# A projected sequence kept as a half-precision part and its rest, and a recurrence's input products in three half-precision passes

## The edit

The copy of the projected sequence out of PSUM becomes half-precision; VectorE subtracts it from the PSUM value and stores the difference as a second half-precision array. Both go to DRAM and come back, as two arrays in place of one. The weights `wbc` and `wtok` are scaled by 1024 and split in the same way at the start, and each input product is made of three half-precision products in the same accumulator (high weight with high and low sequence, low weight with high sequence). The scale is taken back where the results are read. The two values per position for the time step are put together by an addition once an image.

```diff
-        s_t = nc.dram_tensor("s_spill", (B, NS, LP), F32, kind="Internal").ap()
-
-        s_win = bass.AP(s_t.tensor, 0, [[NS * LP, B], [1, DC], [LP, DM], [1, LP - DC]])
+        s_t = nc.dram_tensor("s_spill", (2, B, NS, LP), F16, kind="Internal").ap()
+
+        s_win = [bass.AP(s_t.tensor, h * B * NS * LP, [[NS * LP, B], [1, DC], [LP, DM], [1, LP - DC]]) for h in range(2)]
...
+        wtok_h = sb("wtok_h", [P, 2, 2, P], F16)
+        wbc_h = sb("wbc_h", [P, 2, 2, P], F16)
...
-        s_sb = [wk([P, T // 2])[0:DS + NS, :] for k in range(2)]
-
-
-        s4 = [[wk([P, T]) for d in "fb"] for k in range(2)]
+        s_sb = [wk([P, 2, T // 2], F16)[0:DS + NS] for k in range(2)]
+
+
+        s4 = [[wk([P, 2, T], F16) for d in "fb"] for k in range(2)]
...
+        dtc_h = wk([P, 2, 2, P], F16)
...
-                sp.dma_start(s4[g.slot][0][:], s_win[g.b, :, :, bass.ds(g.i * T, T)]).then_inc(s4_loaded[g.slot], 16)
-                sp.dma_start(s4[g.slot][1][:], s_win[g.b, :, :, bass.ds(g.i * -T + ((NT - 1) * T + PAD), T)]).then_inc(s4_loaded[g.slot], 16)
+                for d, first in enumerate((g.i * T, g.i * -T + ((NT - 1) * T + PAD))):
+                    for h in range(2):
+                        sp.dma_start(s4[g.slot][d][:, h, :], s_win[h][g.b, :, :, bass.ds(first, T)]).then_inc(s4_loaded[g.slot], 16)
...
+                    sp.wait_ge(sl_done, u.count())
+                    sp.sem_inc(passed, 1)
                     for k in range(2):
-                        sp.dma_start(s_t[u.b, :, bass.ds(u.i * T + (PAD + k * T // 2), T // 2)], s_sb[u.slot][k * DS:k * DS + NS, :]).then_inc(s_stored[u.slot], 16)
+                        for h in range(2):
+                            sp.dma_start(s_t[h, u.b, :, bass.ds(u.i * T + (PAD + k * T // 2), T // 2)], s_sb[u.slot][k * DS:k * DS + NS, h, :]).then_inc(s_stored[u.slot], 16)
...
-                sp.wait_ge(padded, 32)
-                sp.dma_start(dtc[:], s_t[b, DM:NS, PAD:PAD + L].rearrange("r (c t) -> c r t", t=P)).then_inc(dt_loaded, 16)
+                sp.wait_ge(padded, 64)
+                for h in range(2):
+                    sp.dma_start(dtc_h[:, h], s_t[h, b, DM:NS, PAD:PAD + L].rearrange("r (c t) -> c r t", t=P)).then_inc(dt_loaded, 16)
...
-                    act.wait_ge(s_stored[u.slot], u.back(2).dma(2))
-                    act.activation(s_sb[u.slot][:], misc_bank[0:DS + NS, 0:T // 2], ACT.Copy).then_inc(s_done, 1)
+                    act.wait_ge(s_stored[u.slot], u.back(2).dma(4))
+                    act.activation(s_sb[u.slot][:, 0, :], misc_bank[0:DS + NS, 0:T // 2], ACT.Copy).then_inc(s_done, 1)
...
-                act.activation(Bs[:], pb[0][:], ACT.Silu, bias=cbB[:, 0:1]).then_inc(bs_done, 1)
+                act.activation(Bs[:], pb[0][:], ACT.Silu, bias=cbB[:, 0:1], scale=1.0 / WSCALE).then_inc(bs_done, 1)
...
+            for w, w_h in ((wtok, wtok_h), (wbc, wbc_h)):
+                link(dve.tensor_scalar(w[:], w[:], WSCALE, None, ALU.mult))
+                link(dve.tensor_copy(w_h[:, 0], w[:]))
+                link(dve.tensor_tensor(w_h[:, 1], w[:], w_h[:, 0], ALU.subtract))
...
+            def rest_of_s(t):
+                u = t.on(4)
+                if u:
+                    dve.wait_ge(s_done, u.count())
+                    dve.tensor_tensor(s_sb[u.slot][:, 1, :], misc_bank[0:DS + NS, 0:T // 2], s_sb[u.slot][:, 0, :], ALU.subtract).then_inc(sl_done, 1)
...
+                dve.wait_ge(dt_loaded, b * 32 + 32)
+                dve.wait_ge(dtT_done, b + 1)
+                dve.tensor_tensor(dtc[:], dtc_h[:, 0], dtc_h[:, 1], ALU.add).then_inc(dt_added, 1)
...
-                dve.tensor_tensor(xv[:], xz[:, :, :, 0, :], cbx[:].unsqueeze(1).to_broadcast([P, M, 2, DI]), ALU.add).then_inc(xv_done, 1)
+                dve.scalar_tensor_tensor(xv[:], xz[:, :, :, 0, :], 1.0 / WSCALE, cbx[:].unsqueeze(1).to_broadcast([P, M, 2, DI]), ALU.mult, ALU.add).then_inc(xv_done, 1)
...
+                if t:
+                    rest_of_s(t)
                 if g:
                     sums(g)
...
                     pe.wait_ge(x1_done, u.count())
-                    pe.wait_ge(s_done, t.at(5).count())
+                    pe.wait_ge(sl_done, t.at(5).count())
...
-                pe.wait_ge(s4_loaded[g.slot], g.dma(2))
+                pe.wait_ge(s4_loaded[g.slot], g.dma(4))
                 pe.wait_ge(t2_done, g.back(1).count(2))
                 pe.wait_ge(t1_done, g.back(1).count())
+                passes = ((0, 0), (0, 1), (1, 0))
                 for k in range(2):
-                    for d in range(2):
-                        ins = mm(pb[k][dir_rows(d), :], wbc[:, d, k * DS:(k + 1) * DS], s4[g.slot][d][:], start=True, stop=True)
+                    for n, (hw, hs_) in enumerate(passes):
+                        for d in range(2):
+                            ins = mm(pb[k][dir_rows(d), :], wbc_h[:, hw, d, k * DS:(k + 1) * DS], s4[g.slot][d][:, hs_, :], start=n == 0, stop=n == 2)
                 ins.then_inc(bc_done, 1)
                 pe.wait_ge(h_done, g.back(1).count(8))
                 pe.wait_ge(ynT_done, g.back(2).count())
                 for m in range(M):
                     for d in range(2):
                         o = (2 * (m % 2) + d) * P
-                        ins = mm(pb[2 + m // 2][:, o:o + P], s4[g.slot][d][:, m * P:(m + 1) * P], wtok[:, d, :],
-                                 start=m % 2 + d == 0, stop=m % 2 + d == 2, skip_group_check=True)
+                        for n, (hw, hs_) in enumerate(passes):
+                            ins = mm(pb[2 + m // 2][:, o:o + P], s4[g.slot][d][:, hs_, m * P:(m + 1) * P], wtok_h[:, hw, d, :],
+                                     start=m % 2 + d == 0 and n == 0, stop=m % 2 + d == 2 and n == 2, skip_group_check=True)
                 ins.then_inc(tok_done, 1)
...
-                pe.wait_ge(dt_loaded, b * 16 + 16)
+                pe.wait_ge(dt_added, b + 1)
```

More of the change, by code:

```diff
@@ L214, in program @@
         bnb = sb("bnb", [P, 1])
-        zeros = sb("zeros", [NS, PAD * B + (LP - L - PAD) * B])
+        zeros = sb("zeros", [NS, (LP - L) * B], F16)
         edges = sb("edges", [P, ROWS, NT * B, NE])
@@ L330, in program @@
         s_done = sem("s_done")
+        sl_done = sem("sl_done")
         s_stored = [dsem(f"s_stored{k}") for k in range(2)]
@@ L365, in program @@
         dt_loaded = plain("dt_loaded")
+        dt_added = plain("dt_added")
         dtT_done = plain("dtT_done")
@@ L445, in _ @@
                 for first, end in ((0, PAD), (PAD + L, LP)):
-                    sp.dma_start(s_t[:, :, first:end].rearrange("b r l -> r b l"),
-                                 zeros[:, 0:(end - first) * B].rearrange("r (b l) -> r b l", b=B)).then_inc(padded, 16)
+                    for h in range(2):
+                        sp.dma_start(s_t[h, :, :, first:end].rearrange("b r l -> r b l"),
+                                     zeros[:, 0:(end - first) * B].rearrange("r (b l) -> r b l", b=B)).then_inc(padded, 16)
             def load_channel(ch):
@@ L538, in after @@
                 for k in range(2):
-                    sp.wait_ge(s_stored[k], b * (16 * NT) + (16 * NT + DCREDIT))
+                    sp.wait_ge(s_stored[k], b * (32 * NT) + (32 * NT + DCREDIT))
                     sp.sem_inc(passed, 1)
@@ L783, in inputs @@
                 act.wait_ge(g_done, g.back(1).count(2))
-                act.activation(Bs[:], pb[0][:], ACT.Silu, bias=cbB[:, 0:1]).then_inc(bs_done, 1)
+                act.activation(Bs[:], pb[0][:], ACT.Silu, bias=cbB[:, 0:1], scale=1.0 / WSCALE).then_inc(bs_done, 1)
                 act.wait_ge(in_done, g.back(1).count())
-                act.activation(Cs[:], pb[1][:], ACT.Silu, bias=cbC[:, 0:1]).then_inc(cs_done, 1)
+                act.activation(Cs[:], pb[1][:], ACT.Silu, bias=cbC[:, 0:1], scale=1.0 / WSCALE).then_inc(cs_done, 1)
                 act.wait_ge(xv_done, g.count())
                 act.wait_ge(yz_done, g.back(1).count())
-                act.activation(zs[:].rearrange("p m d q -> p (m d) q"), xz[:, :, :, 1, :].rearrange("p m d q -> p (m d) q"), ACT.Silu).then_inc(z_done, 1)
+                act.activation(zs[:].rearrange("p m d q -> p (m d) q"), xz[:, :, :, 1, :].rearrange("p m d q -> p (m d) q"), ACT.Silu, scale=1.0 / WSCALE).then_inc(z_done, 1)
                 act.wait_ge(t2_done, g.back(1).count(2))
@@ L878, in _ @@
             n_v[0] += 4
+            dve.wait_ge(vprep, n_v[0])
+            for w, w_h in ((wtok, wtok_h), (wbc, wbc_h)):
+                link(dve.tensor_scalar(w[:], w[:], WSCALE, None, ALU.mult))
+                link(dve.tensor_copy(w_h[:, 0], w[:]))
+                link(dve.tensor_tensor(w_h[:, 1], w[:], w_h[:, 0], ALU.subtract))
             dve.wait_ge(aprep, 1)
@@ L1288, in pairs @@
                     pe.wait_ge(o1_done, t.at(2).count())
-                    pe.wait_ge(s_done, t.at(5).count())
+                    pe.wait_ge(sl_done, t.at(5).count())
                 elif known(g) == 0:
```

(2 more changed lines are left out.)

## The program it belongs to

```python
s = jnp.einsum('bcl,cd->bld', o.reshape(b, c, h * w), fc_in_w)          # 128 -> 32
y1 = _mamba2(s, mam_in_w[0], ...)
y2 = jnp.flip(_mamba2(jnp.flip(s, 1), mam_in_w[1], ...), 1)

def _mamba2(u, W_in, conv_w, conv_b, dt_bias, A_log, D, norm_w, W_out):
    zxbcdt = u @ W_in
    z, xBC, dt = zxbcdt[..., :DI], zxbcdt[..., DI:DI + DI + 2 * DS], zxbcdt[..., -NH:]
    xBC = jax.nn.silu(_causal_dwconv1d(xBC, conv_w, conv_b))            # 4 taps
    xs, Bm, Cm = xBC[..., :DI], xBC[..., DI:DI + DS], xBC[..., DI + DS:]
    ...
    def step(h, inp):                                                   # over the positions
        dA_t, dtx_t, B_t, C_t = inp
        h = dA_t[:, :, None, None] * h + dtx_t[..., None] * B_t[:, None, None, :]
        return (h, jnp.einsum('bhpn,bn->bhp', h, C_t))
    ...
    y = y * jax.nn.silu(z)
    y = y * lax.rsqrt(jnp.mean(y * y, -1, keepdims=True) + 1e-05) * norm_w
    return y @ W_out
```

## Baseline

| | |
|---|---|
| time, median of 3 runs | 8149.92 us (8143.98 to 8153.1) |
| the profiled execution | 8148.63 us, span 8146.9 us |
| busy over the span: TensorE, its weight loads, VectorE, ScalarE, GpSimd | 84%, 51%, 58%, 44%, 27% |
| granted TensorE clock over the span | 0.921 |
| 3250 to 3850 us, steps with both: TensorE, VectorE busy, granted clock | 542.28 and 418.66 of 600 us, 0.95 |
| 7200 to 7500 us, steps with `g` only: TensorE, VectorE busy, granted clock | 288.07 and 201.07 of 300 us, 1.00 |

### Its profile

One profiled execution on the slowest core, in us unless ns is written; L12 is line 12 of the kernel. 1 busy time (PEld: TensorE's weight loads), 2 busy tenths in 40 slices (PEclk: granted clock), 3 DMA queues, 4 the chain that ended last, 5 costly groups with the idle time before them and its releaser, 6 DMA issues.

```text
span 8146.9 us, 204026 instructions
## 1 busy us (share of the span) xinstructions
PE 6818.6 (84%) x70276; PEld 4115.6 (51%) x70276; DVE 4703.4 (58%) x9532; ACT 3547.3 (44%) x5265; POOL 2190.7 (27%) x3611
## 2 busy tenths in 40 slices
PE   6777777777678997997997997998899799799766
PEld 2333333333335664664664665665666466466322
DVE  3333333333375775775775776677677577666533
ACT  2333333333234554554554554555455455333355
POOL 0000000000003443443443443443344344244100
PEclk8888888888898998998998998999999899899888
DMA  7888998888863443443443443443444344344699
GB/s 198 225 226 227 228 227 225 226 228 227 226 217 118 147 147 105 148 148 103 148 147 102 149 147 113 142 147 121 132 147 143 109 147 148 116 142 142 238 426 406
DMA packets 854351, 1447.52 MB, mean 178 GB/s; under 512 B 89764, under 2 KB 504068, under 8 KB 811908
## 3 DMA queue, kind: packets, MB, share of 16 engines
q1 hardware_dynamic: 854020, 1443.68, 59.4%
HBM read 885.54 MB, written 557.85 MB: 177 GB/s over the span
## 4 chain that ended last, share of the span: by engine, by line
PE 47%; DVE 9%; issue 7%; DMA 5%; ACT 3%; DVEq 1%; SPq 0%; POOL 0%; ACTq 0%; POOLq 0%
PE bank L1269 6%; PE bank L1276 6%; PE bank L1306 6%; DVE arena L1043 5%; PE bank L1295 3%; DMA result<-arena 3%; PE bank L1328 3%; PE bank L1235 3%; PE bank L1229 2%; PE bank L1246 2%; PE bank L1230 2%; PE bank L1231 2%; PE bank L1233 2%; ACT arena L798 2%; PE bank L1304 2%
## 5 line engine op out<-in xcount | busy, mean ns | idle before, releaser
L1179 PE MATMUL bank<-arena 32*128 32x512 f16 x15360 | 1057.9, 431 | 565.4 <-DVE arena L911 544.1
L964 DVE SCALAR_TENSOR_TENSOR bank<-arena,dww,bank 128x512 f32<-128x512 f32 x1536 | 1058.1, 750 | 134.0 <-ACT bank L764 134.0
L1179 PEld LDWEIGHTS bank<-arena 32*128 32x128 f16 x15360 | 426.3, 103 | 1191.4 <-issue 909.8
L754 ACT ACTIVATE arena<-bank,lin1b 128x512 f32<-128x512 f32 x256 | 176.6, 690 | 1391.2 <-DVE arena L967 1314.3
L682 POOL TENSOR_TENSOR rs<-ssq,minus_half 128x8 f32<-128x8 f32 x256 | 422.2, 1649 | 1240.5 <-DVE ssq L1066 1240.5
L911 DVE TENSOR_SCALAR arena<-bank 128x512 f32<-128x512 f32 x512 | 329.1, 685 | 644.2 <-PE bank L1179 638.8
L674 POOL TENSOR_TENSOR arena<-arena 128x512 f32<-128x512 f32 x256 | 325.9, 1273 | 1216.2 <-DVE arena L1052 1216.2
L731 ACT ACTIVATE arena<-bank 128x512 f32<-128x512 f32 x512 | 275.6, 589 | 828.9 <-PE bank L1179 824.8
L935 DVE SCALAR_TENSOR_TENSOR arena<-bank,cbias,arena 128x512 f32<-128x512 f32 x256 | 192.1, 750 | 728.3 <-PE bank L1236 689.6
L1043 DVE SCALAR_TENSOR_TENSOR arena<-arena,bank 64x64 f32<-64x64 f32 x2048 | 570.6, 279 | 60.2
L1276 PEld LDWEIGHTS bank<-wtok,arena 128*128 128x128 f32 x4096 | 480.4, 193 | 216.6 <-issue 216.6
(11 more groups left out here) (189 smaller groups left out, 13563.4 us busy)
## 6 DMA issues: line engine op xcount, KB each, us to landing
stack_spill<-arena SPq DMA_DIRECT2D x256, 1024.0 KB, 8.7
arena<-stack_spill SPq DMA_DIRECT2D x257, 512.0 KB, 4.1
arena<-s_spill SPq DMA_DIRECT2D x512, 256.0 KB
arena<-stack_spill SPq DMA_DIRECT2D x514, 192.0 KB, 2.6
arena<-y_spill SPq DMA_DIRECT2D x72, 1024.0 KB, 9.7
arena<-in_traw SPq DMA_DIRECT2D x128, 560.0 KB, 5.3
arena<-center_spill SPq DMA_DIRECT2D x257, 256.0 KB, 4.2
arena<-in_x SPq DMA_DIRECT2D x257, 256.0 KB, 4.6
```

What stands on the lines that cost most here:

```text
L964: dve.scalar_tensor_tensor(rows(acc_odd) if j == 7 else bank_j, block_source(u, j), dww[:, j:j + 1], bank_j, ALU.mult, ALU.add).then_inc(d ...
L1179: ins = mm(bank[r][:], tw[g, j * TG:j * TG + 4 * MB], xx[g, bs, XB + COFF[j]:XB + COFF[j] + W], start=n == 0, stop=n == len(work) - 1)
```

## A guess before measuring

TensorE was taken to bound the 224 steps that do convolution and recurrence together. Terms of -123, -32, +16 and some +10 us gave about -130 us: 8020 us, between 7950 and 8130.

## Measured

Change in run time: -1.8%.

| | before | after |
|---|---|---|
| time, median | 8151.07 us (8143.98 to 8153.1) | 8005.37 us (8000.8 to 8014.07) |
| ratio after to before | | 0.9824, 95% interval 0.9807 to 0.9841 |
| span of the profiled execution | 8146.9 us | 8003.6 us |
| granted TensorE clock over the span | 0.921 | 0.916 |

A forecast was written before the change was run, and what follows sets the result against it.

The forecast's parts named there:

- the two pieces: The recurrence's input products in TensorE's queue: first about 0.55 us less, second about 0.45 us less, -1.0 us a step.
- the strongest other side: Weight loads of 0.10 us that don't hide: second piece 2.4 us or more, about 8190 us; slower had chance 0.14.
- The subtraction: New VectorE work, 98x256 out of PSUM, put before the sums: about 0.4 us a step straight onto the path.
- the steps with both: The 224 steps doing a convolution tile together with a recurrence tile: net about -0.55 us each, -123 us.
- The last image: The last 32 recurrence steps, which have no subtraction: -1.0 us each, -32 us.
- Between the images: Splitting the stores and loads and the addition between the batches: 8 times some 2 us, +16 us.
- slower stretches at the images' ends: Slower stretches at the batches' ends were to take back some 10 us.

## Afterwards

### Why the prediction was right

**The main cause: TensorE needs 0.99 us less a step for the input products, in steps that its queue sets.** It was forecast that three half-precision passes would take the two pieces from f32's times to 1.3 and 1.45 us, -1.0 us together. They take 1.42 and 1.35 us, two misses of 0.1 that cancel; from the first piece's start to the end of the second's it is 2.77 us in place of 3.76 (means of 24 steps). With the f32 products put back, and all else of the change kept, the kernel took 8230.9 us in place of 8005.4: the products are worth 226 us. The forecast's differences of 0.55 and 0.45 come out only by the distances between starts (1.87 and 1.88 us for the f32 pieces), not by the durations of 1.94 and 2.05 us that it gave for them. Three passes cost 2.77/3.76 = 0.74 of an f32 product. The Trainium skill says in "FP8 and Floating Point Precision", section "TensorE Precision Notes", that a true f32 product is four passes through the array, high and low parts of both operands; leaving the low-by-low one out would be three quarters of it, as an estimate, and the trace agrees with 0.74.

**The loads hide, so the strongest other side did not come.** The forecast named it: a weight load of 0.10 us for each product that does not hide, which would make the second piece 2.4 us and the kernel 8190. The changed kernel's 24 products of 128 columns, each with a load of its own (99 ns on average), follow one another every 1.35/24 = 0.056 us, a quarter of what 512 columns take (0.22 us): load and product overlap fully. The Trainium skill, "TensorE: Matmul & The Clock Gate", section "Back-to-back issue gap", gives about 81 ns for each product of 128 columns in such a stream; by that figure the piece would, as an estimate, have been 24 x 0.081 = 1.94 us and gained nothing. The trace has 0.056 us, and decides.

**The subtraction lies on the path, but costs less than its duration.** Forecast: 0.4 us a step, straight onto the path, because it is put ahead of the sums and the input products wait for the last of them. The path is right: in the kernels before and after the products start 0.13 and 0.11 us after the last sum, t1, ends (means of 24 steps), and TensorE is newly idle there, for 0.31 us at a time in a part of the steps. The size was too large. The kernel with f32 products and the subtraction has a step 0.26 us longer than the kernel before (18.59 against 18.33, means of 24 steps). Three things make 0.26 of the 0.42 us that its row shows. VectorE's next instruction starts 0.34 us after the subtraction's start, and ScalarE's copy is done in time, so the sums come 0.35 us later after VectorE's last row copy (0.38 us, 0.03 before). The sum t1, which began 0.82 us after the first sum, now begins 0.78 us after it. And the products follow 0.03 us closer on its end. With the subtraction's arithmetic left out, but its wait and signal kept, the kernel took 7948.1 us, 57 less than the changed one.

**The sum.** Forecast for the steps with both was -0.55 us x 224 = -123 us. Its own terms, -1.0 and +0.4, make -0.6, which would be -134; the slip took it further from the outcome. Measured was -0.67 us over the 217 distances from one step's input products to the next's within an image, -145 us: by means of 24 steps -0.99 for the products, +0.26 for the subtraction in place of +0.4, and +0.07 that the point-wise products behind them take longer up to the transposes, for which there was no term. The last image was forecast at -32 us and came to -32.3: 30 distances became 0.93 us shorter each, and the first 2.6. Between the images +16 was forecast and +15 measured, and mainly for a cause that it named: TensorE's waits before the small transposes there grew from 50.3 us in 8, until the load, to 63.4 in 8, until the addition that now follows two loads.

Two costs were not in the sum. The first is +9.6 us in the first image. Without the subtraction's arithmetic that image takes 306.4 us, as before, so the cost goes with the subtraction, in two ways that no run separated: TensorE waits 1.04 us a step before its product with the weights `lin` in place of 0.57 (means of 22 steps), and from 2230 to 2430 us its granted clock, which has two levels, 1.2 and 2.4 GHz, was 0.91 of the higher one on average, against 0.95 before and 0.97 without the subtraction. From 2350 to 2400 us it was 1.00 before and without the subtraction, and 0.86 after.

The second is +11 us up to the second stage. Some 3 of them belong to the split storage: its edges are filled with zeros by four transfers in place of two, and the load that VectorE waits for at the start of the first stage is issued behind them, at 23.5 us in place of 20.2. The queue before, then after:

```profile
16.69 1.08 SPq L446 DMA_DIRECT2D s_spill<-zeros  x2
...
20.22 0.35 SPq L461 DMA_DIRECT2D arena<-in_traw  x1
```

```profile
16.79 3.48 SPq L452 DMA_DIRECT2D s_spill<-zeros  x4
...
23.51 0.35 SPq L467 DMA_DIRECT2D arena<-in_traw  x1
```

The first product of the first stage starts at 29.7 us before and between 32.2 and 33.7 in the four kernels with the split storage. The six VectorE instructions that split the weights fall into a stretch in which VectorE was idle. The rest of the 11 us is within what kernels with the same first stage differ by (2166.0 to 2176.4 us).

The forecast had allowed 10 us, for slower stretches at the images' ends. That the total came within 15 us is thus partly two misses against each other: 22 us more gain in the steps than forecast, and some 20 us of costs at the start where 10 were allowed elsewhere.

### What to carry to other kernels

Where TensorE's queue sets the step, an f32 product made of three half-precision ones is worth a quarter of its time (0.74 here), if someone can make the high and low parts; the price is set by where on another engine's list the splitting is put. Look for the wait that ends last before the next product, and at what stands ahead of it on that engine: here 0.42 us of VectorE cost 0.26 us a step and 80 us in all (with the split transfers) of 226. Then ask how much a step can still gain: with two of the three passes left out, the products took 1.76 us a step less again, 450 us over 256 steps, but the kernel gained 184 us, because TensorE then waited for ScalarE's results (160 us in 203 waits).

### What the runs showed of the hardware that was not expected

An instruction of an f32 product with 128x128 stationary values takes as long with 64 moving columns as with 128. The timeline of the changed kernel, the products of the mixes with 64 columns:

```profile
4918.01 2.04 PE L1351 MATMUL bank<-arena 128*128 128x64 f32 x16
```

Sixteen with 128 columns, the second input piece as f32, were busy for 2.05 us; by their starts both kinds come every 0.118 us (means of 25 pieces). The half-precision ones with 128 columns come every 0.056 us, so an f32 instruction with 128 columns takes about as long as two of them. With 64 columns the moving columns do not set the pace; that the weight load does is only argued, no run separated it.
